# Attention scores of two 64-deep heads: row-split matmuls replaced by full-depth matmuls against a zero-padded key

### What is the reference?

```python
NH, NKV, D = (32, 8, 64)
GROUPS = NH // NKV
def attention(h, wq, wk, wv, wo):
    b, s, _ = h.shape
    q = (h @ wq).reshape(b, s, NH, D).transpose(0, 2, 1, 3)
    k = (h @ wk).reshape(b, s, NKV, D).transpose(0, 2, 1, 3)
    v = (h @ wv).reshape(b, s, NKV, D).transpose(0, 2, 1, 3)
    k = jnp.repeat(k, GROUPS, axis=1)
    v = jnp.repeat(v, GROUPS, axis=1)
    scores = jnp.einsum('bhqd,bhkd->bhqk', q, k) / jnp.sqrt(jnp.float32(D))
    causal = jnp.tril(jnp.ones((s, s), bool))
    scores = jnp.where(causal, scores, jnp.finfo(scores.dtype).min)
    attn = jax.nn.softmax(scores, axis=-1)
    out = jnp.einsum('bhqk,bhkd->bhqd', attn, v)
    return out.transpose(0, 2, 1, 3).reshape(b, s, NH * D) @ wo
```

### What was edited?

The key is kept twice, as before, but in separate copies: copy 0 has it in partitions 0 to 63 and zeros below, copy 1 has it in partitions 64 to 127 and zeros above. The query part with two heads is multiplied with both copies at once, 128 rows deep and with twice the columns (256 in an even step, 512 in an odd one): 6 matmuls in place of 12. The heads of one matmul are now those of one query part, which also changes the order of heads in PSUM. Scores are made and masked in two halves b, each with its own wait and its own signal: half b waits until half b of the step before has been read. The copies of the key out of PSUM become two of 64 partitions on ScalarE and two on VectorE, and VectorE writes the zeros, four operations on 64 partitions x 2048 elements, at the start of each of the two stages.

```diff
-            self.kT = core.split(name + "_kT", [P, self.buffers, T])
+            self.kT = core.split(name + "_kT", [P, self.buffers, 2, T])
...
+            self.k_blank = s("k_blank")
...
+    def k_halves(self):
+
+        return [(slice(s * self.d, (s + 1) * self.d), s) for s in range(2)]
...
-            if not self.rope:
-                ge(pe, self.exp_ready, 2 * n)
-                for m in range(2):
-                    for x, y, first in (("hi", "lo", True), ("lo", "hi", False), ("hi", "hi", False)):
-                        for b in range(2):
-                            rows = slice(b * self.d, (b + 1) * self.d)
-                            q = {"hi": self.qkT.hi, "lo": self.qkT.lo}[x][rows, self.buffer(parity), m, u * P:(u + 1) * P]
-                            key = {"hi": self.kT.hi, "lo": self.kT.lo}[y][rows, self.buffer(parity), keys]
-                            nc.tensor.matmul(out[:, 2 * b + m, :], q, key, start=first and m == 0, stop=False,
-                                             skip_group_check=True)
-                for b in range(2):
-                    nc.tensor.matmul(out[:, 2 * b:2 * b + 2, k - P:k], c.ident16[:, :],
-                                     self.mask[:, L - P:L].unsqueeze(1).broadcast_to([P, 2, P]),
-                                     start=False, stop=True, skip_group_check=True).then_inc(self.s_ready, 1)
-            for b in range(2 if self.rope else 0):
+            if not self.rope and u == 0 and self.opening(g):
+                pe.wait_ge(self.k_blank, self.stage + 1)
+            for b in range(2):
                 ge(pe, self.exp_ready, 2 * n + b - 1)
...
+                else:
+                    product(nc, out[:, 2 * b:2 * b + 2, :], qkT[:, b, u * P:(u + 1) * P],
+                            self.kT[:, self.buffer(parity), :, keys], True, False)
+                    i = nc.tensor.matmul(out[:, 2 * b:2 * b + 2, k - P:k], c.ident16[:, :],
+                                         self.mask[:, L - P:L].unsqueeze(1).broadcast_to([P, 2, P]),
                                          start=False, stop=True)
                 i.then_inc(self.s_ready, 1)
...
-        yield ((slice(None), self.buffer(parity), tokens),
-               self.core.psum[:, self.PROJ_BANK + m % 2, 0:tokens.stop - tokens.start])
+        for rows, s in self.k_halves():
+            yield ((rows, self.buffer(parity), s, tokens),
+                   self.core.psum[rows, self.PROJ_BANK + m % 2, 0:tokens.stop - tokens.start])
...
-            heads = c.psum[:, self.PV_BANK, :].rearrange("p (s m n) -> p m s n", s=2, n=P)
+            heads = c.psum[:, self.PV_BANK, :].rearrange("p (m s n) -> p m s n", s=2, n=P)
...
+        if not self.rope:
+            for part in (self.kT.hi, self.kT.lo):
+                for rows, own in self.k_halves():
+                    i = v.tensor_scalar(part[rows, :, 1 - own, :], self.core.ones[rows, :].unsqueeze(2).broadcast_to([self.d, self.buffers, T]), 0.0, None, ALU.mult)
+            i.then_inc(self.k_blank, 1)
```

More of the change, by code:

```diff
@@ L1141, in scores @@
-            for b in range(2 if self.rope else 0):
-                ge(pe, self.exp_ready, 2 * n + b - 1)
-                for h in (2 * b, 2 * b + 1):
-                    product(nc, out[:, h, :], qkT[:, h, u * P:(u + 1) * P], qkT[:, self.pairs, keys], True, False)
-                    i = nc.tensor.matmul(out[:, h, :], c.ident16[:, :], self.mask[:, L - k:L],
+            if not self.rope and u == 0 and self.opening(g):
+                pe.wait_ge(self.k_blank, self.stage + 1)
+            for b in range(2):
+                ge(pe, self.exp_ready, 2 * n + b - 1)
+                if self.rope:
+                    for h in (2 * b, 2 * b + 1):
+                        product(nc, out[:, h, :], qkT[:, h, u * P:(u + 1) * P], qkT[:, self.pairs, keys], True, False)
+                        i = nc.tensor.matmul(out[:, h, :], c.ident16[:, :], self.mask[:, L - k:L],
+                                             start=False, stop=True)
+                else:
[3 more added lines that the diff above has]
+                                         self.mask[:, L - P:L].unsqueeze(1).broadcast_to([P, 2, P]),
```

### What did one profiled run look like?

One profiled execution on the slowest core, in us unless ns is written; L12 is line 12 of the kernel. 1 busy time (PEld: TensorE's weight loads), 2 busy tenths in 40 slices (PEclk: granted clock), 3 DMA queues, 4 the chain that ended last, 5 costly groups with the idle time before them and its releaser, 6 DMA issues.

```text
span 2126.7 us, 35188 instructions
## 1 busy us (share of the span) xinstructions
PE 1740.7 (82%) x11468; PEld 1514.0 (71%) x11468; DVE 1164.6 (55%) x2561; ACT 939.0 (44%) x2735; POOL 1101.7 (52%) x820
## 2 busy tenths in 40 slices
PE   3996899987958999985399993974899998459996
PEld 2895788876956888874288883754788886348886
DVE  5446788766453777776233336024577777523333
ACT  1342455542425777765033334052677776313332
POOL 7625554448044655644678722112655644486932
PEclk9997999997979999998599996986999999779998
DMA  7341000013320000011244422000000001133522
GB/s 225 99 142 41 16 26 11 22 29 115 117 66 13 20 19 12 17 40 30 98 160 150 165 60 62 1 0 8 26 14 13 25 5 40 62 131 130 183 70 75
DMA packets 111639, 135.03 MB, mean 63 GB/s; under 512 B 20112, under 2 KB 97424, under 8 KB 111248
## 3 DMA queue, kind: packets, MB, share of 16 engines
q1 hardware_dynamic: 86128, 98.35, 14.7%
q10 hardware_dynamic: 19232, 18.09, 2.6%
q0 software_dynamic: 6144, 16.79, 2.5%
HBM read 105.67 MB, written 27.53 MB: 63 GB/s over the span
## 4 chain that ended last, share of the span: by engine, by line
PE 66%; DVE 13%; ACT 10%; issue 5%; POOL 4%; DMA 1%; ACTq 1%; SPq 0%; DVEq 0%; POOLq 0%
PE psum L76 18%; PE psum L78 17%; PE psum L77 17%; PE psum L1135 5%; ACT d1a_pr L1282 3%; ACT d2a_pr L1282 3%; PE psum L1159 2%; PE psum L1517 2%; PE psum L1138 2%; POOL scattered L436 2%; DVE x L462 1%; DVE stats L174 1%; DVE xn L192 1%; PE psum L1114 1%; ACTq L1958 1%
## 5 line engine op out<-in xcount | busy, mean ns | idle before, releaser
L1038 POOL TENSOR_TENSOR d2a_pr<-d2a_pr,d2a_col 128x512 f32<-128x512 f32 x64 | 94.0, 1468 | 144.0 <-DVE d2a_col L1395 144.0
L1038 POOL TENSOR_TENSOR d1a_pr<-d1a_pr,d1a_col 128x512 f32<-128x512 f32 x64 | 93.9, 1468 | 141.3 <-DVE d1a_col L1395 141.3
L233 PE MATMUL psum<-ident,xn 128*128 128x128 f32 x128 | 31.1, 426 | 123.5 <-DVE xn L192 66.6
L233 PEld LDWEIGHTS psum<-ident,xn 128*128 128x128 f32 x128 | 23.7, 215 | 129.3 <-ACT xn L214 57.6
L1622 DVE TENSOR_TENSOR d1m_hf<-psum,d1m_relu 128x512 f32<-128x512 f32 x46 | 31.8, 691 | 149.1 <-ACT d1m_relu L1568 149.1
L1622 DVE TENSOR_TENSOR d2m_hf<-psum,d2m_relu 128x512 f32<-128x512 f32 x46 | 31.8, 692 | 148.1 <-ACT d2m_relu L1568 148.1
L1482 POOL TENSOR_TENSOR d2m_wts_lo<-raw,d2m_wts_hi 128x2048 fp32r<-128x2048 f32 x24 | 110.4, 4598 | 1.9
L1482 POOL TENSOR_TENSOR d1m_wts_lo<-raw,d1m_wts_hi 128x2048 fp32r<-128x2048 f32 x24 | 110.3, 4596 | 1.9
L1282 ACT ACTIVATE d2a_pr<-psum,d2a_col 128x128 f32<-128x128 f32 (+1 forms) x256 | 104.1, 418 | 7.9 <-DVE d2a_col L1376 5.7
L1282 ACT ACTIVATE d1a_pr<-psum,d1a_col 128x128 f32<-128x128 f32 (+1 forms) x256 | 104.1, 419 | 6.8 <-DVE d1a_col L1376 4.6
L1038 POOL TENSOR_TENSOR a_pr<-a_pr,a_col 128x512 f32<-128x512 f32 (+1 forms) x32 | 46.9, 1467 | 114.3 <-DVE a_col L1395 114.3
(11 more groups left out here) (541 smaller groups left out, 7105.2 us busy)
## 6 DMA issues: line engine op xcount, KB each, us to landing
raw<-in_L_ffn_w SPq DMA_DIRECT2D x48, 1024.0 KB
s_xg<-scattered SPq DMA_DIRECT2D x46, 128.0 KB, 2.3
mixed<-s_y SPq DMA_DIRECT2D x46, 128.0 KB, 1.7
raw<-in_L_ffn_wq SPq DMA_DIRECT2D x16, 256.0 KB, 3.0
raw<-in_L_ffn_wo SPq DMA_DIRECT2D x16, 256.0 KB, 2.8
d1m_xg<-scattered ACTq DMA_DIRECT2D x23, 128.0 KB, 2.1
mixed<-d1m_y ACTq DMA_DIRECT2D x23, 128.0 KB, 1.7
d2m_xg<-scattered ACTq DMA_DIRECT2D x23, 128.0 KB, 2.1
```

The lines of the kernel that those rows point to most:

```text
L233: i = c.nc.tensor.transpose(c.psum[:, t // 2, at:at + P], self.rows[:, t, k * P:(k + 1) * P], c.ident[:, :])
L1038: gp.tensor_tensor(p, p, self.col[:, u % self.SLOTS, 3, :].unsqueeze(2).broadcast_to([P, HG, k]), ALU.mult).then_inc(self.p_ready, 1)
```

### What were the times without the change?

| what | value |
|---|---|
| median of 3 executions | 2128.28 us (2122.42 to 2128.91) |
| profiled execution, its own time | 2128.91 us |
| its span | 2126.7 us |
| granted TensorE clock, mean | 0.914 of full speed |
| d2a loop, 1497 to 1808 us: TensorE busy | 283.07 of 311.00 us, clock 0.99 |
| same stretch: VectorE, ScalarE, GpSimd busy | 225.74, 218.42, 167.46 us |
| score matmuls (L1135), share of the chain of waits | 5% |
| score masks (L1138), share of the chain of waits | 2% |
| exponentials (L1282), mean of one, d1a and d2a | 419 and 418 ns |

### What did the forecast say?

It took TensorE's wait for exponentials and the circle through ScalarE and VectorE as the bound. 0.84 us less 0.4 less some TensorE growth gave 0.25 us per pair, 16 us over two loops of 32 pairs: 2112 us, range 2094 to 2131.

### Did it help?

Slower: a run takes 1.2% more time than it did.

The changed kernel took 2151.57 us (median of 4, 2147.43 to 2153.33) against 2126.78 us for the kernel before (median of 4, 2122.42 to 2128.91): ratio 1.0116, 95% interval 1.0094 to 1.0139. It is slower by 24.8 us.

A forecast was written before the change was run, and what follows sets the result against it.

The forecast's parts named there:

- the circle of exponentials: Attention loops: exponentials, key copy, probability split, maximum, exponentials; each pair of steps adds nearly 0.4 us on ScalarE, similarly on VectorE.
- TensorE's work "hardly changes": Score matmuls in the attention loops: even block saves about 0.3 us, odd block adds about 0.35 us.
- The halved wait: Scores' half 0 needs only the first two exponentials, which end about 0.84 us earlier; TensorE's 28 us wait per loop shrinks.
- The split copies: Key copies in the loops: 64 partitions (378 ns) cost as much as 128 (393 ns); 0.4 us per pair subtracted.
- The zeros: VectorE's zero writes at stage start should hide under the projection of the values.
- a reserve: Part of the subtraction per pair for some TensorE growth, beyond the 0.05 us from the two matmul blocks.
- strongest case for a slower kernel: Circle bound by ScalarE and odd block, halved wait useless, copies cost 22 us: 2150 us; chance of slower 0.13.

### Why was the prediction wrong?

The forecast was 2112 us, 16 us below the 2128.28 us then known for the kernel before; measured were 2151.57 us, 24.8 us slower than the kernel before. The main cause of the loss: the full-depth matmuls (34.7 us) and the split copies of the key (32.6 us) each made the two attention loops longer, and the earlier start of the scores gives back only 42.3 us of the 67.3. The change was taken apart in order, each median in us beside its difference from the line above. A pair is an even and an odd step, and the two loops have 64 of them:

| kernel | median | difference | in each of 64 pairs of steps |
|---|---|---|---|
| before | 2126.56 | | |
| full-depth matmuls, full wait, one copy | 2161.26 | +34.7 | +0.54 |
| and the halved wait and signal | 2118.95 | -42.3 | -0.66 |
| and the split copies (the whole change) | 2151.57 | +32.6 | +0.51 |

**What bounds the loop.** The prediction named the circle of exponentials, key copy, split of the probabilities, maximum and exponentials, beside TensorE, as what sets the pace. Those were the right pieces. With only the copies split in the kernel before, the chain of waits of an even step left TensorE and went through exactly these pieces, and the kernel took 32.5 us more.

**TensorE's work "hardly changes": this step failed first and most.** The prediction took 0.3 us off the even step (128 keys) and put 0.35 us on the odd one (256 keys); the runs show 0.02 us more and 0.53 us more. It compared unlike things. The row-split blocks of 0.88 and 0.90 us were whole blocks, with the slow start of the first matmul in them. The full-depth blocks were six times the spacing of matmuls in mid-stream, 0.12 or 0.23 us. In the trace of the full-depth matmuls alone the first one takes 0.39 us in place of 0.12 in the even step and 0.36 in place of 0.23 in the odd one, and the masks add 0.23 us. So the even block is 1.22 us for 1.20, no shorter than before, and the odd one 1.76 us for 1.23. With full-depth matmuls in odd steps only the kernel still took 2159.18 us, against 2161.26 us with them in all steps.

Why only the odd step grows is seen in TensorE's timeline of the kernel before (start us, us, out<-in and shape; x2 is a pair on the two row halves), two lines of an even step and two of an odd one:

```profile
801.74 0.28 PE L1135 MATMUL psum<-d1a_kT_hi,d1a_qkT_hi 64*128 64x128 f32 x2
801.85 0.28 PE L1135 MATMUL psum<-d1a_kT_lo,d1a_qkT_hi 64*128 64x128 f32 x2
...
806.30 0.28 PE L1135 MATMUL psum<-d1a_kT_lo,d1a_qkT_hi 64*128 64x256 f32 x2
806.42 0.28 PE L1135 MATMUL psum<-d1a_kT_hi,d1a_qkT_lo 64*128 64x256 f32 x2
```

A pair follows the last one after 0.11 us at 128 columns and 0.12 us at 256. A full-depth matmul that does a pair's work costs 0.12 us at 256 columns and 0.23 us at 512. In the odd step the change therefore gives up an overlap of nearly twofold. In the even one the pair was already as slow as one matmul of 256 columns, so there was none to lose and none to gain. The Trainium skill, "TensorEngine Tiling (Array Packing)", Overview, says that the array can be divided into independent tiles and gives up to twofold for a contraction of at most 64. The odd step agrees (0.12 us for a pair, 0.23 us for the one matmul in its place); in the even step the pair at 128 columns gains nothing over one matmul of 256.

**The halved wait.** The first half of the scores now starts behind two of the four exponentials, and the prediction took the length of the other two, 0.84 us in a pair. It measured 0.66 us (42.3 us over 64 pairs) with one copy of the key, and 41.0 us in all with the split copies. The mechanism was right: with full-depth matmuls and one copy, TensorE's wait for the exponentials in the d1a loop fell from 27.6 to 5.2 us. The size was put about a quarter too high (0.84 for 0.66): the second half of the scores still starts only behind the last exponential (at 802.32 us, where the exponentials end at 802.27), which fits a gain of less than two exponentials. In the whole change, with the split copies, the wait is only halved (28.0 to 14.0 us).

**The split copies.** That 64 partitions cost nearly as much as 128 was right (376 ns for 393 ns on ScalarE, 422 for 424 on VectorE). Its price was put at about 0.4 us in a pair and measured 0.51 us. The step that failed here is that the prediction named about 0.4 us on each of the two engines and then took only one of them. VectorE's first subtraction starts only when ScalarE has made both copies, and the split of the probabilities stands behind both subtractions in VectorE's order. From the last exponential to the next it takes 3.48 us for 2.80 with only the copies split, 0.68 us more. Splitting ScalarE's copy alone cost 22.7 us of the 32.5, which leaves about 10 us for VectorE's second subtraction; that is a difference and was not measured by itself. In time the two extra operations (0.38 and 0.42 us) come to 0.51 us in a pair and not to their sum.

**The zeros** cost nothing that the trace shows, as forecast: four operations of about 1.2 us each, followed by 10.02 us of waiting on VectorE.

**The sum.** The prediction had, per pair, -0.84 us for the wait, 0.4 for the copies and 0.19 for the matmuls (0.05 by its two blocks, the rest as a reserve): -0.25. Measured are 0.54 - 0.66 + 0.51 = 0.39, or 25 us in 64 pairs. Of the 0.64 us between them, 0.35 lie in the matmuls (0.54 against 0.19), 0.18 in the wait and 0.11 in the copies. The prediction's strongest case for a slower kernel, 2150 us, hit the time by luck, for the wrong reason: it had the halved wait give nothing, and the copies alone cost 22 us. The halved wait gave 42 us, the matmuls took 35 of them, and the copies cost 33.

### What carries over to other kernels?

Compare whole blocks with whole blocks: six matmuls at the head of a block are not six times the spacing of matmuls in mid-stream, and two row-split matmuls side by side are worth something only where each has enough columns (here 256, not 128). An operation split over halves of the partitions cost nearly twice its time here on ScalarE and VectorE, and where one engine follows the other on the circle both extra times count (0.51 us in a pair for 0.38 and 0.42). A change made of several parts should be priced and taken apart part by part: here one part was worth 42 us. With the split copies left out the kernel ran at 0.9968 of the time before, but it leaves the second copy of the key zero, so its scores are not the right ones and the 8 us are no gain to be had. The halved wait together with the row-split matmuls, which would keep the part that gains and leave out the two that lose, was not run.

### What was not expected of the hardware?

A pair of 64-deep matmuls with 128 columns each takes 0.11 us, hardly less than a pair with 256 columns each (0.12 us). The Trainium skill, "TensorE: Matmul & The Clock Gate", What happens when you issue a matmul, Back-to-back issue gap, takes the spacing in a stream of weight loads and matmuls to be set by both kinds of instruction; that fits these two lines, where each matmul has a weight load of its own, but no run here separates the two. The first full-depth score matmul of a block takes 0.36 to 0.50 us on the chain where the next one of its size takes 0.12 or 0.23 us. A wait for ScalarE is not needed for that: with the full-depth matmuls alone it is 0.39 us at 256 columns behind such a wait, and 0.36 us at 512 columns straight behind the transposes; in the changed kernel it is 0.50 us at 512 columns behind the wait. What sets it was not tested.
